# A third double-bank feature tile and another TensorE order in the attention loop

**Trace summary.** One profiled execution on the slowest core, in us unless ns is written; L12 is line 12 of the kernel. 1 busy time (PEld: TensorE's weight loads), 2 busy tenths in 40 slices (PEclk: granted clock), 3 DMA queues, 4 the chain that ended last, 5 costly groups with the idle time before them and its releaser, 6 DMA issues. The chain is left out here.

```text
span 208.1 us, 6560 instructions
## 1 busy us (share of the span) xinstructions
PE 192.4 (92%) x2197; PEld 152.8 (73%) x2197; DVE 144.0 (69%) x467; ACT 127.3 (61%) x303; POOL 122.1 (59%) x156
## 2 busy tenths in 40 slices
PE   6799999888899999999999998999999999999960
PEld 6557666565566666666666667999999999999960
DVE  4899698568989888888888887555554555555440
ACT  3268868648766666666666755655665566556620
POOL 2059792100027666666666410588888788888784
PEclk9999999999999999999999999999999999999997
DMA  4721899999202122122116692788999999997230
GB/s 134 238 83 10 217 208 171 189 294 306 53 28 67 64 67 65 65 68 67 62 61 171 211 246 88 201 179 187 198 199 221 220 176 207 223 217 142 24 32 7
DMA packets 32464, 29.47 MB, mean 142 GB/s; under 512 B 5905, under 2 KB 24753, under 8 KB 32433
## 3 DMA queue, kind: packets, MB, share of 16 engines
q1 hardware_dynamic: 25792, 24.82, 45.6%
q0 software_dynamic: 6640, 4.24, 16.2%
HBM read 20.10 MB, written 11.49 MB: 152 GB/s over the span
## 5 line engine op out<-in xcount | busy, mean ns | idle before, releaser
L435 POOL DMA_INDIRECT out<-k_all,slots_all x39 | 60.9, 1562 | 21.9 <-DMA out<-res 9.0
L787 ACT ACTIVATE q_all<-feat,w_slot 128x128 f32<-128x128 f32 x156 | 44.4, 368 | 29.2 <-PE feat L638 29.2
L405 POOL DMA_INDIRECT sorted_x<-rows_all,place_i x32 | 31.5, 984 | 18.5 <-PE feat L534 7.2
L638 PE MATMUL feat<-v_all,w_slot 128*128 128x128 f32 x312 | 41.3, 275 | 0.0
L638 PEld LDWEIGHTS feat<-v_all,w_slot 128*128 128x128 f32 x312 | 38.0, 192 | 0.4 <-issue 0.4
L400 POOL TENSOR_SCALAR o_bias<-kv_sum,den_eps 128x1 f32<-128x1 f32 x32 | 9.8, 306 | 30.4 <-PE feat L523 23.9
L736 ACT ACTIVATE k_feat<-feat 128x1024 f32<-128x1024 f32 x16 | 16.4, 1024 | 15.9 <-PE feat L523 15.9
L962 DVE TENSOR_SCALAR k_feat<-feat 128x1024 f32<-128x1024 f32 x16 | 19.6, 1224 | 9.1 <-PE feat L523 9.1
L743 ACT ACTIVATE q_feat<-feat 128x1024 f32<-128x1024 f32 x16 | 16.4, 1024 | 11.2 <-PE feat L534 11.2
L1052 DVE SCALAR_TENSOR_TENSOR gated_b<-b_all,slots_all,out_row 128x128 f32<-128x128 f32 x39 | 13.7, 352 | 11.2 <-issue 11.2
L650 PE MATMUL o_bank<-w_sb,q_all 128*128 x160 | 21.2, 276 | 0.1
(11 more groups left out here) (139 smaller groups left out, 311.7 us busy)
## 6 DMA issues: line engine op xcount, KB each, us to landing
w_slot<-w1x SPq DMA_DIRECT2D x39, 258.0 KB
sorted_x<-ones_f SPq DMA_DIRECT2D x1, 2535.0 KB, 22.6
w1x<-in_w SPq DMA_DIRECT2D x1, 2048.0 KB, 27.5
out<-res SPq DMA_DIRECT2D x16, 128.0 KB, 1.7
x_all<-in_x SPq DMA_DIRECT2D x7, 256.0 KB, 4.2
slots_all<-sorted_x SPq DMA_DIRECT2D x23, 65.0 KB, 3.3
out<-k_all,slots_all POOLq DMA_INDIRECT x39, 4.8
slots_all<-sorted_x SPq DMA_DIRECT2D x1, 520.0 KB, 5.9
```

Of the source, the lines that this page charges most:

```text
L405: pool.indirect_dma_start(sorted_x, bass.IndirectOffsetOnAxis(ap=place_i[:, t:t + 1], axis=0), rows_all[:, t, :], None).then_inc(x_moved, 16)
L435: pool.indirect_dma_start(out_rows, bass.IndirectOffsetOnAxis(ap=slot_rows[j % SLOT_RING][:, D + 1:XW].bitcast(I32), axis=0), y_sb[j % Y_R ...
L638: ins = pe.matmul(bank[:, a * P:(a + 1) * P], w1_slot[j % W1_RING][:, a * P:(a + 1) * P], xsT[j % X_RING][:, :], start=True, stop=True)
L787: act.activation(hidden_T[j % H_RING][:, a * P:(a + 1) * P], hid_bank[j % HID][:, a * P:(a + 1) * P], ACT.Gelu, bias=w1_slot[j % W1_RING][ ...
```

**Starting point.**

- median of 3 runs: 209.73 us (209.66 to 210.29)
- profiled execution: 209.97 us, its span 208.1 us
- granted TensorE clock, mean of the span: 0.994 of full speed
- busy, share of the span: PE 92%, PEld 73%, DVE 69%, ACT 61%, POOL 59%
- PE busy, 60 to 132 us (attention loop): 70.13 of 72.00 us
- DVE, ACT, POOL busy there: 59.47, 47.20, 39.25 us
- PE busy, 145 to 208 us (expert stage): 56.02 of 63.00 us

**Task.**

```python
xn = layernorm(x)
q, k, v = heads(xn @ Wq + bq), heads(xn @ Wk + bk), heads(xn @ Wv + bv)
qp = relu(q @ rw) + 1e-6          # per head: 8 -> 64 features
kp = relu(k @ rw) + 1e-6
kv = einsum('bhsf,bhsd->bhfd', kp, v)
o  = einsum('bhsf,bhfd->bhsd', qp, kv) / (sum_f qp * kp.sum(s) + 1e-6)
attn = o @ Wo + bo
e, gate = top1(xn @ wr + br)      # gate = p1 / (p1 + p2)
ffn = gate * (gelu(xn @ w1[e] + b1[e]) @ w2[e] + b2[e])
out = x + attn + ffn
```

**Modification.** The tiles of the turned matrix and of the projection become the two halves of a third feature tile `feat2`. From batch 4 on (`TURNING`), a set of features takes two of the three tiles in rotation; batches 0 to 3 keep to the first two. The turned matrix then lies in the key-value bank, and the projection in the output bank. ScalarE and VectorE each read half of the first tile of a set (512 columns), and ScalarE reads the second tile (1024 columns); a semaphore counts the two parts apart, so that the next set waits for the first part alone from batch 4 on, and for both before. On TensorE an iteration becomes: key features of i, outputs of i-2, key values of i-1, query features of i, projection of i-3, turned matrix of i-1. ScalarE saves the turned matrix between the two parts of the query relu. VectorE's mask of the key values moves ahead of its query relu, and the residual and the turn of the outputs go behind it. The key values of the last batch are made after the loop.

```diff
@@ -50,6 +50,8 @@
...
 HID = 3
+TURNING = 4
+IN_LOOP = NBATCH - 3
 REGS = 3
...
@@ -167,26 +169,26 @@
...
-        feat = [ctx.enter_context(nc.psum_tensor(f"feat{n}", [P, 1024], F32)) for n in range(2)]
+        feat = [ctx.enter_context(nc.psum_tensor(f"feat{n}", [P, 1024], F32)) for n in range(3)]
         kv_ps_t = ctx.enter_context(nc.psum_tensor("kv_bank", [P, 512], F32))
-        kt_ps_t = ctx.enter_context(nc.psum_tensor("kt_bank", [P, 512], F32))
         o_ps_t = ctx.enter_context(nc.psum_tensor("o_bank", [P, 512], F32))
-        w_ps_t = ctx.enter_context(nc.psum_tensor("w_bank", [P, 512], F32))
-        xnT_bank = [kv_ps_t[:, :], kt_ps_t[:, :]]
+        kt_ps_t, w_ps_t = feat[2][:, 0:512], feat[2][:, 512:1024]
+        xnT_bank = [kv_ps_t[:, :], kt_ps_t]
         q_bank = [feat[n][:, 0:CN] for n in range(2)]
...
         kv_bank = kv_ps_t[:, 0:2 * (P + 1)].rearrange("p (a n) -> p a n", a=2)
-        o_bank, kt_bank, wo_bank = o_ps_t[:, :], kt_ps_t[:, :], w_ps_t[:, 0:K * D]
-        last_bank = feat[0][:, 512:1024]
+        o_bank, wo_bank = o_ps_t[:, :], o_ps_t[:, 0:K * D]
+        tail_wo_bank = w_ps_t[:, 0:K * D]
+        last_bank = feat[1][:, 0:512]
         last_wo_bank = kt_ps_t[:, 0:K * D]
         b1_bank = w_ps_t[:, 512 - E * IB:512]
-        hid_bank = [feat[0][:, 0:I], feat[0][:, I:2 * I], feat[1][:, 0:I]]
-        xsT_bank = [feat[1][:, I:I + P], kv_ps_t[:, 0:P]]
-        late_bank = [kt_ps_t[:, :], o_ps_t[:, :]]
+        hid_bank = [feat[0][:, 0:I], feat[1][:, 0:I], feat[1][:, I:2 * I]]
+        xsT_bank = [feat[0][:, I:I + P], kv_ps_t[:, 0:P]]
+        late_bank = [kt_ps_t, o_ps_t[:, :]]
         out_row_bank = w_ps_t[:, E * TILES + E:E * TILES + E + D]
...
@@ -238,6 +240,21 @@
...
+        def feat_pair(n):
+            if n < 2 * TURNING:
+                return feat[0], feat[1]
+            u = 2 * (n - 2 * TURNING + 1) % 3
+            return feat[u], feat[(u + 1) % 3]
+        def turned_bank(i):
+            return kv_ps_t[:, 0:S] if TURNING <= i < NBATCH else kt_ps_t[:, 0:S]
+        def projected_bank(b):
+            return wo_bank if b < IN_LOOP else tail_wo_bank if b < NBATCH - 1 else last_wo_bank
         def v_rows(at):
...
@@ -513,25 +530,30 @@
...
             def k_features(b):
-                s = b % 2
-                due(pe, q_act, b)
+                due(pe, q_act, 2 * b if b < TURNING else 2 * b - 1)
                 due(pe, q_dve, b)
+                if b == TURNING:
+                    pe.wait_ge(ranks_read, 1)
+                    pe.wait_ge(ka_ready, TURNING - 1)
+                pair = feat_pair(2 * b)
                 for k in range(K):
...
                         at = (g % 2) * 512 + k * GH * F
-                        ins = pe.matmul(feat[g // 2][:, at:at + GH * F], k_all[r, b * S + k * P:b * S + (k + 1) * P],
+                        ins = pe.matmul(pair[g // 2][:, at:at + GH * F], k_all[r, b * S + k * P:b * S + (k + 1) * P],
                                         rw_bd[r, :], start=True, stop=True)
...
             def q_features(b):
-                pe.wait_ge(k_act, b + 1)
+                pe.wait_ge(k_act, 2 * b + 2 if b < TURNING else 2 * b + 1)
                 pe.wait_ge(k_dve, b + 1)
+                due(pe, q_act, 2 * b)
+                pair = feat_pair(2 * b + 1)
                 for half in range(2):
...
                         at = (g % 2) * 512 + half * S
-                        ins = pe.matmul(feat[g // 2][:, at:at + S], rw_bd[r, half * P:(half + 1) * P],
+                        ins = pe.matmul(pair[g // 2][:, at:at + S], rw_bd[r, half * P:(half + 1) * P],
                                         q_all[r, b * S:(b + 1) * S], start=True, stop=True)
...
@@ -539,6 +561,10 @@
...
                 v_in(pe, b + 1)
+                pe.wait_ge(k_act, 2 * b + 2)
+                pe.wait_ge(k_dve, b + 1)
+                if b >= TURNING:
+                    pe.wait_ge(ka_ready, b)
                 for par in range(2):
...
@@ -551,16 +577,17 @@
...
                 for par in range(2):
-                    ins = pe.transpose(kt_bank[:, par * P:(par + 1) * P], kv_T[(i - 1) % 2][:, par, :], ident[:, :])
+                    ins = pe.transpose(turned_bank(i)[:, par * P:(par + 1) * P], kv_T[(i - 1) % 2][:, par, :], ident[:, :])
                 ins.then_inc(turn_ps, 1)
...
             def outputs(b):
...
                 pe.wait_ge(ka_ready, b + 1)
-                pe.wait_ge(q_act, b + 1)
+                pe.wait_ge(q_act, 2 * b + 2)
                 pe.wait_ge(q_dve, b + 1)
...
                     due(pe, pk_ready, 2 * b)
+                    due(pe, r_ready, b - 1)
                 bank = o_bank if b < NBATCH - 1 else last_bank
...
@@ -571,9 +598,11 @@
...
             def out_project(b):
                 pe.wait_ge(tok_ready, b + 1)
-                if b < NBATCH - 1:
-                    due(pe, r_ready, b)
-                bank = wo_bank if b < NBATCH - 1 else last_wo_bank
+                bank = projected_bank(b)
+                if b < IN_LOOP:
+                    pe.wait_ge(pk_ready, 2 * (b + 2))
+                elif IN_LOOP < b < NBATCH - 1:
+                    pe.wait_ge(r_ready, b)
                 for k in range(K):
...
@@ -593,19 +622,15 @@
...
                     outputs(i - 2)
+                if i >= 1:
+                    key_values(i - 1)
+                q_features(i)
+                if i >= 3:
+                    out_project(i - 3)
                 if i == 1:
...
                     turn(i)
-                q_features(i)
-                if i == 3:
-                    pe.wait_ge(ranks_read, 1)
-                if i >= 3:
-                    out_project(i - 3)
-                if i == NBATCH - 1:
-                    pe.wait_ge(placed, 3)
-                    pe.wait_ge(w2_in, 16)
-                key_values(i)
                 if i == 1:
...
@@ -651,6 +676,9 @@
...
+            pe.wait_ge(placed, 3)
+            pe.wait_ge(w2_in, 16)
+            key_values(15)
             outputs(14)
...
@@ -733,15 +761,24 @@
...
                 due(act, kv_ps, b - 1)
-                act.activation(k_feat[s][:, 0:2 * GH, 0:P], feat[0][:, :].rearrange("p (c n) -> p c n", n=P), ACT.Relu) \
+                first, second = feat_pair(2 * b)
+                act.activation(k_feat[s][:, 0:GH, 0:P], first[:, 0:512].rearrange("p (c n) -> p c n", n=P), ACT.Relu) \
                     .then_inc(k_act, 1)
-            def q_relu(b):
+                act.activation(k_feat[s][:, 2 * GH:4 * GH, 0:P], second[:, :].rearrange("p (c n) -> p c n", n=P), ACT.Relu) \
+                    .then_inc(k_act, 1)
+            def q_relu_first(b):
                 s = b % 2
...
                 due(act, o_ps, b - 1)
-                act.activation(q_feat[s][:, 0:NC // 2, :].rearrange("p c n -> p (c n)"), feat[0][:, :], ACT.Relu)
-                act.activation(q_feat[s][:, NC // 2:3 * NC // 4, :].rearrange("p c n -> p (c n)"), feat[1][:, 0:512], ACT.Relu) \
+                first = feat_pair(2 * b + 1)[0]
+                act.activation(q_feat[s][:, 0:NC // 4, :].rearrange("p c n -> p (c n)"), first[:, 0:512], ACT.Relu) \
+                    .then_inc(q_act, 1)
+            def q_relu_second(b):
+                s = b % 2
+                second = feat_pair(2 * b + 1)[1]
+                act.activation(q_feat[s][:, NC // 2:NC, :].rearrange("p c n -> p (c n)"), second[:, :], ACT.Relu) \
                     .then_inc(q_act, 1)
...
@@ -757,7 +794,7 @@
             def save_turned(i):
...
                 due(act, o_ps, i - 2)
-                act.activation(ka[i % 2][:, :], kt_bank[:, 0:S], ACT.Copy).then_inc(ka_ready, 1)
+                act.activation(ka[i % 2][:, :], turned_bank(i), ACT.Copy).then_inc(ka_ready, 1)
...
@@ -770,11 +807,10 @@
...
                     save_outputs(i - 2)
-                if i == NBATCH - 1:
+                q_relu_first(i)
+                if i >= 1:
                     save_turned(i)
-                q_relu(i)
-                if 1 <= i < NBATCH - 1:
-                    save_turned(i)
+                q_relu_second(i)
                 if i == 2:
...
@@ -959,20 +995,22 @@
...
                 due(dve, kv_ps, b - 1)
-                dve.tensor_scalar(k_feat[s][:, 2 * GH:4 * GH, 0:P], feat[1][:, :].rearrange("p (c n) -> p c n", n=P),
+                first = feat_pair(2 * b)[0]
+                dve.tensor_scalar(k_feat[s][:, GH:2 * GH, 0:P], first[:, 512:1024].rearrange("p (c n) -> p c n", n=P),
                                   0.0, None, ALU.max).then_inc(k_dve, 1)
...
             def q_relu(b):
...
                 due(dve, o_ps, b - 1)
-                dve.tensor_scalar(q_feat[s][:, 3 * NC // 4:NC, :].rearrange("p c n -> p (c n)"), feat[1][:, 512:1024],
+                first = feat_pair(2 * b + 1)[0]
+                dve.tensor_scalar(q_feat[s][:, NC // 4:NC // 2, :].rearrange("p c n -> p (c n)"), first[:, 512:1024],
                                   0.0, None, ALU.max).then_inc(q_dve, 1)
...
             def residual(b):
...
```

(14 more changed lines are left out.)

**Effect.** Run time went down by 1.1%.

The changed kernel takes 207.16 us (median of 7 runs, 206.84 to 208.3) against 209.68 us before: ratio 0.9885, 95% interval 0.9857 to 0.9912. It is 2.5 us faster, 1.2%.

What follows compares the result with a forecast made beforehand. The prediction took ScalarE's loop as the new limit, period about 4.85 us: 5.5 us gained over 11 periods, about 2 lost early and 0.6 after the loop, sum minus 2.9, so 206.8 us, range 204.3 to 209.8.

Steps and rivals of the forecast that it cites:

- The chain: Batches 4 to 15: key features, VectorE's relu, query features and ScalarE's relus through two feature tiles set the 5.35 us period.
- The third tile as what breaks it: From batch 4, next features wait only for the first part of a relu (0.59 or 0.65 us), so the chain goes.
- ScalarE's loop as the new limit: Attention loop: ScalarE's saves, relus and outputs, 3.86 us, plus about 1 us of TensorE work and handoffs: period about 4.85.
- The gain in the loop: Batches 4 to 15: period about 4.85 us, 0.5 less, over 11 periods: 5.5 us gained.
- The first four batches: Batches 0 to 3, still on two tiles: split query relus must end before the next key features; about 2 us lost.
- Behind the loop: After the loop, key values of batch 15 wait for the last turned matrix: about 0.6 us lost.
- The sum: Whole kernel: loop gain of 5.5 us against losses of about 2 and about 0.6 us, given as minus 2.9 us.

**Why the prediction was right, and where its terms were off.**

The main cause: before the change the period (from one batch's key features to the next's) of the attention loop was set by the handoff through two feature tiles. Key features, VectorE's relu of 1024 columns, query features and ScalarE's relu of 1536 columns followed each other, 5.35 us in all, and TensorE's other work fitted in between. With half of the key-value matmuls left out of the old kernel the period stayed at 5.35 us and 0.40 us of waiting for the query relu came to light. With the third tile that chain is gone and TensorE's own stream sets the period, 5.01 us, but for an estimated 0.08 us in which its key features wait for VectorE's part of the query relu: the same matmuls left out of the changed kernel bring it to 4.57 us. Eleven periods shrink by 4.1 us; about 1.3 us of that is lost at the two ends, and the median falls by 2.5 us (209.68 to 207.16; 206.8 was forecast; the two profiled spans differ by 2.9).

- **The chain, right.** The prediction added it up from the starts and ends in the timelines of TensorE, VectorE and ScalarE, and it is what the experiments show. TensorE was busy in 97% of the loop before, and yet its work was not the limit. It stood close behind, though: with the third tile and the old order, and no wait left for the turned matrix, the period was 5.23 us.
- **The third tile as what breaks it, right.** With the new order but only two feature tiles for all batches the kernel took 222.03 us, with a period of 6.35 us and 1.39 us of waiting for the query relu in each.
- **ScalarE's loop as the new limit, wrong.** The prediction took 4.85 us from ScalarE's sum (3.86) and about 1 us of TensorE's work and handoffs. ScalarE waits 0.73 and 0.23 us for TensorE in each period of the changed kernel, and followed it down to 4.57 us when half of the key-value matmuls were left out. So its loop is at most 4.57, and the limit is TensorE's stream at 5.01.
- **The gain in the loop, mis-sized.** 0.5 us a period was forecast, 5.5 in all; it is 0.37 and 4.1, since TensorE's own stream was put at "much the same" as ScalarE's 4.85, with no sum behind it.
- **The first four batches, mis-sized the other way.** About 2 us lost were forecast, because the query relu, with the save of the turned matrix now in its middle, must end before the next key features. The stretch is 0.4 us longer, though one set of key values (about 1 us) has moved out of it: 1.4 us of waiting. The save is only part of it. In front of batch 1 the wait grew from 0.61 to 1.63 us with no save in the relu yet: the key values that used to run during this wait now run behind the next key features.
- **Behind the loop, nearly right.** 0.6 forecast, 0.85 measured. There is the predicted wait of 0.56 us for the last turned matrix. But the moved key values (about 1 us) also stand there now, and that was not in the prediction; a wait of 0.45 us in front of an output projection went away.
- **The sum, right by luck.** Minus 5.5 plus 2.6 was forecast; minus 4.1 plus 1.3 came. Two errors of about 1.3 us cancel.

Of the order the prediction said only that it puts work between the two sets of features. With the third tile and the old order, and the turned matrix saved ahead of the query relu, the kernel took 207.26 us: as good as the change. Its period is 5.23 us, so of the 4.1 us that the loop gained 1.7 came without the new order, and the order is worth 0.22 us a period, 2.4 in all; but that kernel is 2.1 us faster than the change in the first batches and behind the loop. So the tile, the relu split and a save in the right place (with VectorE's moved residual and turn of the outputs, which that kernel keeps) account for the whole gain in the total; the new order moves it into the loop and pays for it at the ends. The relu split without the third tile, in the old order, was not tried. The tile alone does not do it: with the old order and the save left behind the first query relu, the kernel took 213.40 us, because the tile's two banks were bought by letting key values and turned matrix share one, and TensorE waited 0.39 us a period for that.

What makes TensorE's stream 0.22 us shorter in the new order was not tried by itself; that it is the tile shape is argued, not shown. The weight loads pause 0.12 to 0.41 us wherever the matmul's tile shape (32\*128, 128\*32 or 128\*128 in the profile) changes, four times an iteration in place of six, and 0.08 us or not at all where it stays. The Trainium skill, TensorEngine Tiling (Array Packing), section Tiling Modes, says that changing the tiling mode drains TensorE; these pauses fit that, though the trace shows no drain as such. Up to 0.07 us of the 0.22 can be another wait in the old order: there it is 1.15 us from the query features to the projection, against 1.08 in the change.

**What to carry to other kernels.**

When two engines hand a buffer back and forth, follow one buffer from start to start across the timelines: if these pieces add up to the period, another buffer can help, even where every engine looks busy. Then add up, from start to start, the groups of the engine that comes next, without their waits, since that sum is the new floor, and look at what the buffer's memory was taken from: banks that now share work bring waits of their own. A new order has to be paid at the ends of its pipeline too; compare totals, not periods.

**What the hardware showed that was not expected.**

A TensorE that looked full was not the limit. The stretch from 57 to 112 us in the kernel before, and then in the changed kernel (columns: stretch, length, busy time and instructions of PE, PEld, DVE, ACT, POOL, then granted clock, DMA share, GB/s):

```profile
57.00:112.00 55.00, 54.23 (x882) 35.53 (x886) 45.77 (x120) 36.42 (x61) 35.00 (x49) 1.00 0.21 65
```

```profile
57.00:112.00 55.00, 54.51 (x946) 38.78 (x946) 45.97 (x126) 44.12 (x76) 35.64 (x53) 1.00 0.29 91
```

PE's busy time is nearly the same, 54.23 and 54.51 us, while 7% more matmuls went through (946 against 882); the busy time of the weight loads shows the difference, 35.53 and 38.78 us. The Trainium skill, Perfetto Trace Analysis, section Identifying the Most-Contended Engine, says that matmul busy time is not a good measure of how close a kernel is to its roofline, and names the busy share of the weight loads as one of two to use in its place. These two rows agree: the weight loads tell the two kernels apart, the matmuls' busy time does not. The granted clock was 1.00 (2.4 GHz) in both, so it has no part in the difference.
